# A 4096 x 2048 x 2048 product in split fp32 taken by one step of Strassen's algorithm

**Profiler page.** The page is one execution under the profiler, slowest core; times in us unless marked ns, Lnnn a source line. Parts: engine busy times, 40 slices in busy tenths (PEclk is TensorE's granted clock), DMA queues, the critical chain, the costliest instruction groups (busy, mean ns, idle before and its releaser), DMA issues.

```text
span 1604.0 us, 20784 instructions
## 1 busy us (share of the span) xinstructions
PE 1584.4 (99%) x8241; PEld 1441.3 (90%) x8241; DVE 883.8 (55%) x1181; ACT 273.2 (17%) x459; POOL 66.6 (4%) x35
## 2 busy tenths in 40 slices
PE   7899999999999999999999999999999999999999
PEld 6899999999999999999998788888888888888887
DVE  8734444453544545344449655565556556655656
ACT  5211111111111111111124111111111111111110
POOL 5100000000000000000000000000000000000000
PEclk9999999999999999999999999999999999999999
DMA  6321212122111212112136433344343434333432
GB/s 235 136 79 66 78 65 92 51 80 78 65 65 65 92 55 89 65 65 78 65 136 245 183 157 143 159 172 168 123 177 157 171 130 183 157 153 148 183 157 118
DMA packets 36467, 196.00 MB, mean 122 GB/s; under 512 B 4064, under 2 KB 4832, under 8 KB 20320
## 3 DMA queue, kind: packets, MB, share of 16 engines
q1 hardware_dynamic: 36448, 195.74, 31.9%
HBM read 145.39 MB, written 50.33 MB: 122 GB/s over the span
## 4 chain that ended last, share of the span: by engine, by line
PE 96%; DVE 0%; ACT 0%; issue 0%
PE z_ps L841 88%; PE d_ps L854 6%; PE z_ps L993 1%; PE z_ps L865 0%; PE z_ps L864 0%; PE d_ps L884 0%; PE z_ps L951 0%; DVE stage L798 0%; DVE temp L795 0%; PE z_ps L854 0%; DVE z_split L789 0%; ACT z_split L498 0%; PE z_ps L940 0%; DVE rowsum L621 0%
## 5 line engine op out<-in xcount | busy, mean ns | idle before, releaser
L841 PE MATMUL z_ps<-w_hi,x_hi 128*128 128x384 f32 (+2 forms) x2528 | 647.6, 353 | 15.6 <-DVE w_lo L505 8.5
L841 PE MATMUL z_ps<-w_lo,x_hi 128*128 128x384 f32 (+2 forms) x2528 | 645.6, 353 | 0.0
L841 PE MATMUL z_ps<-w_hi,x_lo 128*128 128x384 f32 (+2 forms) x2528 | 645.2, 353 | 0.0
L841 PEld LDWEIGHTS z_ps<-w_hi,x_hi 128*128 128x128 f32 x2528 | 450.0, 188 | 61.3 <-issue 7.7
L841 PEld LDWEIGHTS z_ps<-w_lo,x_hi 128*128 128x128 f32 x2528 | 449.7, 188 | 39.4 <-DVE w_lo L634 0.5
L841 PEld LDWEIGHTS z_ps<-w_hi,x_lo 128*128 128x128 f32 x2528 | 449.8, 188 | 38.7
L510 DVE TENSOR_TENSOR x_lo<-x_raw,x_hi 128x512 fp32r<-128x512 f32 x256 | 181.5, 710 | 355.3 <-ACT x_hi L413 350.8
L413 ACT CAST x_hi<-x_raw 128x512 fp32r<-128x512 f32 x252 | 156.9, 624 | 906.5 <-PE z_ps L841 498.9
L516 DVE TENSOR_TENSOR z_split<-z_ps,z_split 128x768 fp32r<-128x768 f32 x32 | 30.7, 958 | 173.3 <-ACT z_split L421 173.3
L523 DVE TENSOR_TENSOR z_split<-z_ps,z_split 128x1024 fp32r<-128x1024 f32 x31 | 38.0, 1225 | 152.3 <-ACT z_split L423 152.3
L854 PE MATMUL d_ps<-z_split,agg_hi 128*128 128x512 f32 x252 | 81.8, 406 | 0.0
(11 more groups left out here) (109 smaller groups left out, 687.9 us busy)
## 6 DMA issues: line engine op xcount, KB each, us to landing
x_raw<-in_xT SPq DMA_DIRECT2D x63, 1024.0 KB, 4.8
stage<-in_x SPq DMA_DIRECT2D x32, 1024.0 KB, 6.8
out<-stage SPq DMA_DIRECT2D x31, 1024.0 KB, 3.9
dense_first_half<-first_half SPq DMA_DIRECT2D x32, 512.0 KB, 2.9
stage<-in_w_second SPq DMA_DIRECT2D x32, 512.0 KB, 3.9
first_half<-dense_first_half SPq DMA_DIRECT2D x32, 512.0 KB, 7.5
stage<-in_w_first SPq DMA_DIRECT2D x15, 544.0 KB, 4.7
x_raw<-in_xT SPq DMA_DIRECT2D x4, 256.0 KB, 5.1
```

The costliest lines, as they stand in the source:

```text
L841: last = nc.tensor.matmul(z_ps[par][:, c, 0:e - a], xt[:, k, :], wt[:, k, a:e], start=(k == 0 and xt is x_hi and wt is w_hi), stop=(k == K ...
```

**Timings so far.**

| quantity | value |
|---|---|
| time, median of 3 runs | 1603.54 us (1603.33 to 1605.18) |
| profiled execution's own time (span) | 1604.0 us |
| TensorE (PE) matmul busy | 1584.4 us, 99% |
| TensorE weight load (PEld) busy | 1441.3 us, 90% |
| VectorE (DVE) busy | 883.8 us, 55% |
| ScalarE (ACT) busy | 273.2 us, 17% |
| GpSimd (POOL) busy | 66.6 us, 4% |
| DMA | 196.00 MB, 122 GB/s mean, 31.9% of 16 engines |
| chain of waits that ended last | PE 96%, of it line 841 (the big product) 88% |

**Task.**

```python
h = gelu(cond @ W0 + b0); h = gelu(h @ W1 + b1)
att = softmax(h @ W2 + b2)                              # 32 x 8
agg_w = einsum('bk,koi->boi', att, weight)              # 32 x 128 x 128
agg_b = att @ bias_k                                    # 32 x 128
cond_out = einsum('boi,bih->boh', agg_w, x) + agg_b[:, :, None]   # x: 32 x 128 x 2048
X = cond_out.reshape(4096, 2048)
dots = softmax(X @ centroids.T / 0.1)                   # 64 clusters
hits = dots > 0.01
query_sel, cluster_sel = any(hits, axis=1), any(hits, axis=0)
dense = X @ W.T + bias                                  # 2048 x 2048 weights
out = x + where(query_sel[:, None] & cluster_sel[assignments][None, :], dense, 0)
```

**Change tried.** X (4096 rows) is cut into two groups of 16 batches and two halves of the contraction, W.T into two by two blocks of 1024 x 1024. Seven phases each take one product of (a block or a sum or difference of two blocks of X) by (the same of W.T), with 16 units of one batch and 8 tiles of the contraction. Products that serve two output blocks are kept as partial sums in four DRAM buffers (m5, m2, n, k) of 16 x 128 x 1024 and added by VectorE; an output block is complete in phases 2, 3, 5 and 6, and only then is it mixed by agg_w, masked and added to x. GpSimd makes the sums of the blocks (add_x, add_w), keeps the column sums of W.T and adds the residual (add_fin). The cluster scores leave the big product: in phases 0 and 1 the centroids are the stationary operand and two batches of x move past them in matmuls of 256 columns (dots), whose result is turned (turn_dots) and mixed (mix_dots). agg_w of all batches is made in phases 0 and 1, stored in DRAM and loaded again for each unit. The rings are 11 split weight tiles, 11 raw weight tiles and 8 raw x blocks. All 112 units are written out, without hardware loops; the sync engine issues all transfers.

```diff
+HALF = 1024
+KH = 8
+UNITS = 16
+CHUNK = 4
+X_BLOCKS = [((0, 0), (0, 1)), ((1, 0), (1, 1)), ((0, 0),), ((1, 1),), ((0, 0), (1, 1)), ((0, 1), (1, 1)), ((1, 0), (0, 0))]
+X_SIGN = [1, 1, 0, 0, 1, -1, -1]
+W_BLOCKS = [((1, 1),), ((0, 0),), ((0, 1), (1, 1)), ((1, 0), (0, 0)), ((0, 0), (1, 1)), ((1, 0), (1, 1)), ((0, 0), (0, 1))]
+W_SIGN = [0, 0, -1, -1, 1, 1, 1]
+USES = [
+    [("keep", None, "m5")],
+    [("keep", None, "m2")],
+    [("done", "m5", None), ("sub", "m2", "n")],
+    [("done", "m2", None), ("sub", "m5", "k")],
+    [("add", "k", "k"), ("add", "n", "n")],
+    [("done", "k", None)],
+    [("done", "n", None)],
+]
+BLOCK = {2: (0, 1), 3: (1, 0), 5: (0, 0), 6: (1, 1)}
+DONE = [ph for ph in range(PHASES) if ph in BLOCK]
+X_RING, W_RING, RAW_RING, C_RING, AGG_RING, FIN_RING = 8, 11, 4, 4, 4, 3
+AHEAD = {3: 0, 6: 1, 9: 2}
...
+        dx_hi = sb_early("dx_hi", [P, 2, HALF], F32R)
+        dx_lo = sb_early("dx_lo", [P, 2, HALF], F32R)
+        c_w = sb_early("c_w", [P, KT, 2, NC], F32R)
...
+        partial = {name: nc.dram_tensor(f"partial_{name}", [UNITS, P, HALF], F32, kind="Internal").ap()
+                   for name in ("m5", "m2", "n", "k")}
+        agg_dram = nc.dram_tensor("agg_all", [B, P, 2 * P], F32, kind="Internal").ap()
...
+                    if before is None:
+                        sp.wait_ge(x_lo_ready, 2 * UNITS - 1 + slot % 2)
+                    else:
+                        m, j = before
+                        if USES[m // UNITS][j][0] == "done":
+                            sp.wait_ge(z_lo_ready, place(m) + 1)
+                        else:
+                            sp.wait_ge(c_out[slot], 16 * PLAN[m, j][2])
+                    m, j = next((16 * ph + n % UNITS, j) for ph in reversed(range(n // UNITS))
+                                for j, use in enumerate(USES[ph]) if use[2] == of)
+                    sp.wait_ge(c_out[PLAN[m, j][0]], 16 * PLAN[m, j][2])
+                    sp.dma_start(c_buf[:, slot, :], partial[of][n % UNITS, :, :]).then_inc(c_in[slot], 16)
...
+            def add_x(n):
+                ph = n // UNITS
+                if X_SIGN[ph] == 0:
+                    return
+                a, b = x_index(n, 0), x_index(n, 1)
+                pool.wait_ge(x_in[a % X_RING], landed(a, X_RING))
+                pool.wait_ge(x_in[b % X_RING], landed(b, X_RING))
+                if n < 2 * UNITS and n >= 2:
+                    pool.wait_ge(x_lo_ready, n - 1)
+                nc.gpsimd.tensor_tensor(x_of(n), x_raw[:, a % X_RING, :], x_raw[:, b % X_RING, :],
+                                        ALU.add if X_SIGN[ph] > 0 else ALU.subtract).then_inc(x_summed, 1)
+            def add_w(ph, kt):
+                if W_SIGN[ph] == 0:
+                    return
+                a, b = w_index(ph, kt, 0), w_index(ph, kt, 1)
+                ra, rb_ = w_raw[:, a % RAW_RING, :], w_raw[:, b % RAW_RING, :]
+                pool.wait_ge(w_in[a % RAW_RING], landed(a, RAW_RING))
+                pool.wait_ge(w_in[b % RAW_RING], landed(b, RAW_RING))
+                if ph in (2, 3):
+                    done = 15 * (ph - 2)
+                    if kt == 0:
+                        if ph == 2:
+                            pool.wait_ge(onehot_ready, 1)
+                        else:
+                            pool.wait_ge(rowsum_made, 1)
+                        nc.gpsimd.tensor_tensor(col_sum[:, :], ra, rb_, ALU.add).then_inc(col_summed, 1)
+                    else:
+                        pool.wait_ge(col_summed, done + 2 * kt - 1)
+                        nc.gpsimd.tensor_tensor(col_sum[:, :], col_sum[:, :], ra, ALU.add).then_inc(col_summed, 1)
+                        pool.wait_ge(col_summed, done + 2 * kt)
+                        nc.gpsimd.tensor_tensor(col_sum[:, :], col_sum[:, :], rb_, ALU.add).then_inc(col_summed, 1)
+                    pool.wait_ge(col_summed, done + 2 * kt + 1)
+                nc.gpsimd.tensor_tensor(ra, ra, rb_, ALU.add if W_SIGN[ph] > 0 else ALU.subtract).then_inc(w_summed, 1)
+            def add_fin(f):
+                slot = f % FIN_RING
+                pool.wait_ge(fin_in[slot], landed(f, FIN_RING))
+                pool.wait_ge(masked_ready, f + 1)
+                nc.gpsimd.tensor_tensor(fin[:, slot, :], fin[:, slot, :], temp[:, f % 2, :], ALU.add).then_inc(fin_ready, 1)
...
+            add_x(1)
+            for n in range(STEPS):
+                ph, u = divmod(n, UNITS)
+                if n + 2 < STEPS:
+                    add_x(n + 2)
+                if ph + 1 < PHASES:
+                    if u in AHEAD:
+                        add_w(ph + 1, AHEAD[u])
+                    if u in (11, 13):
+                        add_w(ph + 1, 3 + (u - 11) // 2)
+                if n >= 1 and (n - 1) // UNITS in BLOCK:
+                    add_fin(place(n - 1))
+                if ph + 1 < PHASES and u == UNITS - 1:
+                    for kt in range(5, KH):
+                        add_w(ph + 1, kt)
+            add_fin(4 * UNITS - 1)
...
+            def split_block(f):
+                n = UNITS * DONE[f // UNITS] + f % UNITS
+                act.wait_ge(block_ready, f + 1)
+                if f >= 1:
+                    act.wait_ge(dense_made, f)
+                else:
+                    act.wait_ge(dx_used, 4 * PAIRS)
+                nc.scalar.copy(z_hi[:, :], c_buf[:, PLAN[n, 0][0], :]).then_inc(z_hi_ready, 1)
...
+            def combine(n, i):
+                how, of, to = USES[n // UNITS][i]
+                slot, loads, stores, before = PLAN[n, i]
+                dve.wait_ge(z_made, n + 1)
+                dve.wait_ge(c_in[slot], 16 * loads)
+                got = two(c_buf[:, slot, :])
+                if how == "sub":
+                    made = nc.vector.tensor_tensor(got, z_ps[n % 2][:, :, :], got, ALU.subtract)
+                    made = nc.vector.tensor_tensor(got, got, z_ps[n % 2][:, :, :], ALU.add)
+                if how == "done":
+                    made.then_inc(block_ready, 1)
+                else:
+                    made.then_inc(sum_ready, 1)
...
+                    dve.wait_ge(rowsum_in, 16)
+                nc.vector.scalar_tensor_tensor(out=temp[:, f % 2, :], in0=rb[:, 0, :], scalar=agg_b[:, b:b + 1],
+                                               in1=rb[:, 1, :], op0=ALU.mult, op1=ALU.add).then_inc(offset_ready, 1)
+            def add_dense(f):
+                dve.wait_ge(offset_ready, f + 1)
+                dve.wait_ge(dense_made, f + 1)
+                nc.vector.tensor_tensor(two(temp[:, f % 2, :]), two(temp[:, f % 2, :]), d_ps[:, :, :],
+                                        ALU.add).then_inc(dense_drained, 1)
+                dve.wait_ge(mask_ready, 4)
+                nc.vector.scalar_tensor_tensor(out=temp[:, f % 2, :], in0=temp[:, f % 2, :],
+                                               scalar=query_sel[:, b:b + 1], in1=row_mask[:, a:e], op0=ALU.mult,
+                                               op1=ALU.mult).then_inc(masked_ready, 1)
...
+            def split_dots_x(pair, c):
+                index = 4 * pair + 2 * (c // 2)
+                of = x_raw[:, index % X_RING:index % X_RING + 2, (c % 2) * BANK:(c % 2 + 1) * BANK]
+                hi = dx_hi[:, c % 2, :].bitcast(F32).rearrange("p (k b t) -> p b k t", k=CHUNK, b=2)
+                to = dx_lo[:, c % 2, :].rearrange("p (k b t) -> p b k t", k=CHUNK, b=2)
+                dve.wait_ge(dx_hi_ready, 4 * pair + c + 1)
+                nc.vector.tensor_tensor(to, of.rearrange("p b (k t) -> p b k t", k=CHUNK), hi,
+                                        ALU.subtract).then_inc(dx_lo_ready, 1)
...
+                if n % 2 == 0 and 0 <= pair < PAIRS:
+                    split_dots(pair)
+                if 2 * UNITS <= n - 1:
+                    combine(n - 1, 0)
+                if n + 1 < STEPS:
+                    split_x(n + 1)
+                if (n - 1) // UNITS in BLOCK:
+                    split_block(place(n - 1))
+                if 2 * UNITS <= n - 1 and len(USES[(n - 1) // UNITS]) > 1:
+                    combine(n - 1, 1)
+                if n < 2 * UNITS:
+                    for c in ((0, 1) if n % 2 == 0 else (2, 3)):
+                        split_dots_x(n // 2, c)
+                if n <= B:
+                    make_agg(n - 1)
+                if n % 2 == 0 and 0 <= pair < PAIRS:
+                    split_xc(pair)
+                if n % 2 == 1 and 0 <= (n - 3) // 2 < PAIRS and n >= 3:
+                    find_hits((n - 3) // 2)
+                    merge_hits((n - 3) // 2)
+                if (n - 1) // UNITS in BLOCK:
+                    f = place(n - 1)
+                    if f == 1:
+                        mask_dense(0)
+                    make_offset(f)
+                    add_dense(f)
+                    if f >= 1:
+                        mask_dense(f)
+                if n < STEPS and ph + 1 < PHASES:
+                    if u in AHEAD:
+                        split_w(ph + 1, AHEAD[u])
```

(233 more changed lines are left out.)

1220 lines of the change are left out of this document (506 added, 714 removed).

**Predicted.** The prediction took TensorE as the bound: 1216 us big product, 87 mixing, 72 scores, some 20 small matmuls, about 20 start and 14 drain, near 1430; some 50 of stalls and boundaries made 1480 us, range 1425 to 1550.

**Effect.** The kernel now needs 1.2% more time.

The changed kernel took 1623.32 us (median of 4 runs, 1619.44 to 1627.04) against 1604.36 us before (4 runs, 1603.33 to 1605.38): ratio 1.0119, 95% interval 1.0099 to 1.0139. It is slower by 1.2%. The profiled execution took 1624.2 us at a mean granted clock of 0.946.

What follows compares the result with a forecast made beforehand.

Steps and rivals of the forecast that it cites:

- TensorE alone would need about 1430 us: Whole kernel: big product 1216 us, mixing 87, scores 72, small matmuls some 20, start about 20, drain 14; end near 1430.
- VectorE and GpSimd take turns, which costs 1 to 1.5 us of stall in each unit of phases 1, 2 and 5: Inside units: the two engines together need 11.6 to 15.2 us against TensorE's 10.9 or 12.2; less stall in phase 3.
- Two borders, before phases 2 and 3, cost about 10 us each: At these two boundaries, nine GpSimd additions (22 us) for the last three weight tiles fall in one unit.
- some 50: Whole kernel: total in us given for unit stalls and the two boundaries, added to TensorE's 1430 to reach 1480.
- DMA is not the limit, about 300 GB/s: Transfers in each unit: at most 3.6 MB; the start had moved 249 GB/s at a share of 0.69.
- The strongest way to the other side, strict turns and late drains, 1640 us: VectorE and GpSimd alternate strictly, late drains delay next units, averaging 14.3 us per unit; any slower outcome had chance 0.04.

**Why the prediction was wrong.**

The prediction was 1480 us, in a range of 1425 to 1550, faster with a chance of 0.95. The kernel took 1623.32 us, 1.2% more than before.

The main cause: at five of the six borders between phases TensorE waits for the last three weight tiles of the next phase, which are loaded, summed by GpSimd and split one behind the other through a ring of four raw blocks, two for each tile. The six borders cost 142 us in the profiled execution. With those three tiles of phases 2 to 6 left out, and nothing else, the kernel took 1500.96 us; with all weights of phases 1 to 6 left out, 1447.98 us.

Step by step:

- *TensorE alone would need about 1430 us.* Right in the sum. In the run with the later weights left out, 112 units of 10.88 us are 1219 us (forecast 1216), 64 mixes of 1.42 us 91 (87), the scores and small products 32 x (13.34 - 10.88) = 79 (92), start and drain about 27 + 14 = 41 (34): 1430 us. That it came out so close is in part luck: the scores were put 13 us too high, the other terms 14 us too low. The whole kernel took 1448 us in that run, about 12 of the 18 us more in one unit of phase 2, where the masks are made.
- *VectorE and GpSimd take turns, which costs 1 to 1.5 us of stall in each unit of phases 1, 2 and 5.* The turns are there, their price was smaller: the pauses inside the phases came to 21 us in phase 1 (1.3 for a unit), 6 in phase 2 and 7 in phase 5 (0.4 for a unit). In phases 1 and 2 they came with GpSimd's additions for the column sums of the weights: with 28 of those 30 left out, all the pauses inside the phases fell from 36 to 12 us. VectorE's operations on two SBUF operands were lengthened (x_lo from x_raw 1.68 us on average, w_lo 1.67, against 1.22 when alone), and those that read PSUM were not, as two groups of the page after show:

```profile
L712 DVE TENSOR_TENSOR c_buf<-c_buf,z_ps 128x1024 f32<-128x1024 f32 x96 | 117.0, 1219 | 248.4 <-PE z_ps L1088 214.3
...
L694 DVE TENSOR_TENSOR x_lo<-x_raw,x_hi 128x1024 fp32r<-128x1024 f32 x80 | 134.4, 1681 | 7.2 <-ACT x_hi L581 7.2
```

  In a unit that ends a block, two of VectorE's six operations, or three of seven, read PSUM and run beside GpSimd. The Trainium skill, page "SBUF — State Buffer", section "SBUF: two separate sides", says that VectorE and GpSimd share a port pair under an exclusive lock, taken among others by a VectorE operation with two SBUF inputs against a GpSimd operation that reads SBUF. The trace agrees: 1.68 us with two SBUF inputs, 1.219 us with one from PSUM.
- *Two borders, before phases 2 and 3, cost about 10 us each.* This is the step that failed. They cost 31 and 32 us, and those before phases 4, 5 and 6, which were put at nothing, cost 24, 30 and 21 us. The forecast saw nine additions of 2.4 us (22 us) in one unit and let about half of them hide behind it; loads and splits in series with them were not counted. The description of the change, written with the prediction, gives the ring of raw weights 11 tiles, but in the diff the list `8, 11, 4, 4, 4, 3` gives 8 blocks to x, 11 tiles to the split weights and 4 blocks to the raw ones. With 4, tile 7 is loaded only after tile 5 is split: two rounds of load, sum, cast and subtraction, 17 and 15 us before phase 3. With the transfers of the three late tiles left out the kernel took 1575.67 us, with the column additions left out 1578.26. No run had a larger raw ring or issued the late loads earlier, so what either would give back is not shown.
- The terms were also not added up: the units' stalls (1 to 1.5 us for 48 units, 48 to 72 us) and two borders of 10 us make 68 to 92 us, and the text says "some 50". With them the forecast would have been 1500 to 1520 us, still under the measured time.
- Nothing was counted for two things that come with a border. The drain of the last unit stands behind the splits in VectorE's program, which kept TensorE from the work it had: with the splits of tiles 5 to 7 moved behind the drain, the kernel took 1591.89 us, 31 less. And after the wait TensorE runs at clock 0.50 for some microseconds, which cost 2.6 us at the border before phase 3. The lower clock came back after the other four of these waits (0.50 to 0.71 over the first 4 to 7 us) and inside phase 1 (0.66 from 341 to 346 us of the span). The same 6426 matmuls were busy for 1435.9 us, at a mean granted clock of 0.946, and for 1406.7 us at 0.990 with the later weights left out. So at most 29 of the 175 us between these two kernels are slower matmuls, by the busy time; they lie within the sums for borders and pauses.
- *DMA is not the limit, about 300 GB/s.* The rate was right (312 GB/s at a share of 0.93 in one stretch of phase 3) and the units there were full. But before phase 5 the weight load waited in the sync engine's queue behind stores of partial sums of 8 to 9 us each, so one border was longer by its transfers: without the late transfers it cost 9 us instead of 30, where the four other such borders lost 4 to 10 us.
- *The strongest way to the other side, strict turns and late drains, 1640 us.* The measured time came close to that, by another way. Units of phases 3 and 6 were 12.3 us long, as TensorE alone would have them.

So the step of Strassen's algorithm did take off what it promises: 1604 us became 1430 us of TensorE's time. 142 us went back at the borders, 36 us inside the phases, and the rest, about 16 us, mostly in the unit with the masks.

**What to carry to other kernels.**

Where work is cut into phases, cost each border by itself: list the tiles that the next phase needs, count how many the rings let you prepare ahead, and treat the others as a chain of load, sum and split in series, twice if the ring turns twice. The tiles prepared ahead cost little at a border, and the last three of each phase cost 20 to 30 us here. The others are not free either: making them, with the eight tiles of phase 1, cost 53 us in all, the difference between the kernel without the last three tiles (1500.96 us) and the one without any weights of phases 1 to 6 (1447.98). In an in-order engine program, put nothing that waits for a transfer ahead of what another engine already waits for; moving three splits behind the drain gave 31 us here.

**What the runs showed of the hardware.**

An operation of VectorE that has one operand in PSUM was never lengthened by GpSimd: the 64 additions of d_ps took 1.220 to 1.222 us each and the 96 additions of z_ps 1.206 to 1.222, with GpSimd busy for 562 of 1624 us. Here one of them begins 0.36 us into an addition of GpSimd and takes its usual time (start us, duration us):

```profile
1327.15 2.42 POOL L504 TENSOR_TENSOR x_raw<-x_raw 128x1024 f32<-128x1024 f32 x1
...
1327.51 1.22 DVE L712 TENSOR_TENSOR c_buf<-c_buf,z_ps 128x1024 f32<-128x1024 f32 x1 [2.85 <-PE z_ps L1088]
```

Splits of equal size on two SBUF operands took 1.56 to 1.70 us on average (z_lo, w_lo, x_lo from x_raw, dx_lo), and single operations on two SBUF operands up to 3.4 us (the offset, 1.27 us when alone).

How long a transfer takes did not follow from the DMA share. Storing 512 KB of a partial sum took 3.1 us in the median in phase 3 (k, share 0.88 from 770 to 950 us) and 3.5 us in phase 2 (n, 0.76 from 520 to 740 us), but 9.0 and 9.5 us in phase 4 (k and n, 0.85 from 1000 to 1140 us), where each unit stores two of them. No run shows why.
